# Seventeen-term message sums and first-layer attention values from weighted raw features, in a two-layer GAT and four-step message-passing kernel

## What was changed

Values of layer 0: no state of an edge's end is multiplied by the heads' weights any more. For groups of eight steps VectorE multiplies the 32 raw features of either end by the four softmax weights and adds both ends (128 numbers a step); TensorE turns the result, ScalarE evicts it, TensorE multiplies it by one 128 x 64 matrix (embedding times head weights, formed once in the set-up), and ScalarE evicts the product into `y64`, for this layer in another buffer. The constant part moves into a bias (`W_VB`). The logits stage projects and stores only the far end's state. Messages: the bias product becomes a seventeenth term in the buffer of products, written there by ScalarE, and one sum over seventeen terms writes `y32`; the intermediate sums and the addition go.

```diff
-            turned = r3[:, 2 * T:2 * T + 512].rearrange("p (l f h) -> p l f h", l=2, h=HEADS)
+            turned = r3[:, 2 * T:2 * T + 256].rearrange("p (f h) -> p f h", h=HEADS)
             dve.wait_ge(ld, 48)
-            for l in range(2):
-                for t in range(2):
-                    rows = slice(HF * t, HF * t + HF)
-                    m = v.tensor_copy(turned[rows, l],
-                                      wt[rows, W_XW[l] + 256 * t:W_XW[l] + 256 * t + 256]
-                                      .rearrange("p (h f) -> p f h", h=HEADS))
+            for t in range(2):
+                rows = slice(HF * t, HF * t + HF)
+                m = v.tensor_copy(turned[rows],
+                                  wt[rows, W_XW[1] + 256 * t:W_XW[1] + 256 * t + 256]
+                                  .rearrange("p (h f) -> p f h", h=HEADS))
             m.then_inc(prep_dve, 1)
             dve.wait_ge(prep_dve, 1)
-            for l in range(2):
-                m = v.tensor_copy(wt[:, W_XW[l]:W_XW[l] + 256], turned[:, l].rearrange("p f h -> p (f h)"))
+            v.tensor_copy(wt[:, W_XW[1]:W_XW[1] + 256], turned.rearrange("p f h -> p (f h)"))
...
+            v.tensor_tensor(wt[:, W_VB:W_VB + 1], ps[:, 0, 8:9], dcol(D_BC[0]), ALU.add)
+            v.tensor_copy(wt[:, W_VX:W_VX + HF], ps[:, 6, 0:HF]).then_inc(prep_dve, 1)
+            dve.wait_ge(prep_dve, 5)
+            v.tensor_tensor(wt[:, W_VX:W_VX + HF], wt[:, W_VX:W_VX + HF], ps[:, 7, 0:HF], ALU.add)
...
+            for h in range(HEADS):
+                rows = slice(HF * (h % 2), HF * (h % 2) + HF)
+                first = W_XW[0] + 256 * (h % 2) + HF * h
+                mm(ps[:, 6 + h % 2, 0:HF], h0t[rows, h // 2 * P:h // 2 * P + P], wt[rows, first:first + HF],
+                   start=h < 2, stop=h >= 2)
+            mm(ps[:, 0, 8:9], dv[:, D_WC[0]:D_WC[0] + P], dcol(D_C0), start=True, stop=True)
...
+        y64_of = [x_[:].rearrange("p (f t) -> p f t", t=T) for x_ in (r2, r1)]
+        y64 = y64_of[1]
+        rows64 = r1[:].rearrange("p (t f) -> p t f", f=HF)
...
-                    sp.dma_start(blk(ht_dram[0], b), ht_flat[slot]).then_inc(s_st, 16)
+                    sp.dma_start(blk(h0d_dram, b), ht_flat[slot][:, 0:QB * 256]).then_inc(s_st, 16)
...
-                        rhs = xtb[slot][:, q0 * 256:(q0 + nq) * 256]
+                        rhs = xtb[slot].rearrange("p (q d c) -> p q d c", q=QB, d=2)[:, q0:q0 + nq, 1, :]
                         for h in range(2):
-                            m = mm(ps[:, 2 + 2 * g + h, 0:nq * 256], wt[:, (W_H0A, W_H0B)[h]:(W_H0A, W_H0B)[h] + P],
+                            m = mm(ps[:, 2 + 2 * g + h, 0:nq * P], wt[:, (W_H0A, W_H0B)[h]:(W_H0A, W_H0B)[h] + P],
...
+        def gat_values0():
+
+            sems = phase_sems("v0", "near far u tr ut mm y")
+            s_near, s_far, s_u, s_tr, s_ut, s_mm, s_y = sems
+            phase_over(sems)
+            SPANS = [(t, min(8, T - t)) for t in range(0, T, 8)]
+            G = len(SPANS)
+            mix, own, mix_t = ([r3[:, (2 * i + s) * 1024:(2 * i + s + 1) * 1024] for s in range(2)] for i in range(3))
+
+            def past(eng, done, n):
+                if n > 0:
+                    eng.wait_ge(done, n)
+
+            def pe_(pe):
+                mm, tr = nc.tensor.matmul, nc.tensor.transpose
+
+                def product(g):
+                    t0, n = SPANS[g]
+                    pe.wait_ge(s_ut, g + 1)
+                    past(pe, s_y, g - 1)
+                    for t in range(n):
+                        m = mm(ps[:, 4 + g % 2, t * HF:(t + 1) * HF], mix_t[g % 2][:, t * P:(t + 1) * P],
+                               wt[:, W_VX:W_VX + HF], start=True, stop=True)
+                    m.then_inc(s_mm, 1)
+
+                for g, (t0, n) in enumerate(SPANS):
+                    pe.wait_ge(s_u, g + 1)
+                    past(pe, s_ut, g - 1)
+                    for t in range(n):
+                        w = tr(ps[:, 2 * (g % 2) + t // 4, t % 4 * P:(t % 4 + 1) * P], mix[g % 2][:, t * P:(t + 1) * P],
+                               ident)
+                    w.then_inc(s_tr, 1)
+                    if g:
+                        product(g - 1)
+                product(G - 1)
+
+            def act_(act):
+                a = nc.scalar.activation
+
+                def rows(g):
+                    t0, n = SPANS[g]
+                    act.wait_ge(s_mm, g + 1)
+                    a(y64_of[0][:, :, t0:t0 + n].rearrange("p f t -> p t f"),
+                      ps[:, 4 + g % 2, 0:n * HF].rearrange("p (t f) -> p t f", f=HF), ACT.Identity).then_inc(s_y, 1)
+
+                for g, (t0, n) in enumerate(SPANS):
+                    act.wait_ge(s_tr, g + 1)
+                    past(act, s_mm, g - 1)
+                    a(mix_t[g % 2][:, 0:n * P],
+                      ps[:, 2 * (g % 2):2 * (g % 2) + 2, :].rearrange("p k c -> p (k c)")[:, 0:n * P],
+                      ACT.Identity).then_inc(s_ut, 1)
+                    if g:
+                        rows(g - 1)
+                rows(G - 1)
+
+            def dve_(dve):
+                v = nc.vector
+
+                def weighed(g, buf, d, done):
+                    t0, n = SPANS[g]
+                    v.tensor_tensor(buf[g % 2][:, 0:n * P].rearrange("p (t h f) -> p t h f", h=HEADS, f=XF),
+                                    xg[:, d, t0:t0 + n, :].unsqueeze(2).broadcast_to([P, n, HEADS, XF]),
+                                    alv[:, t0:t0 + n, d, :].unsqueeze(3).broadcast_to([P, n, HEADS, XF]),
+                                    ALU.mult).then_inc(done, 1)
+
+                weighed(0, mix, 0, s_near)
+                weighed(0, own, 1, s_far)
+                for g, (t0, n) in enumerate(SPANS):
+                    if g + 1 < G:
+                        past(dve, s_tr, g)
+                        weighed(g + 1, mix, 0, s_near)
+                    dve.wait_ge(s_near, g + 1)
+                    dve.wait_ge(s_far, g + 1)
+                    v.tensor_tensor(mix[g % 2][:, 0:n * P], mix[g % 2][:, 0:n * P], own[g % 2][:, 0:n * P],
+                                    ALU.add).then_inc(s_u, 1)
+                    if g + 1 < G:
+                        past(dve, s_u, g)
+                        weighed(g + 1, own, 1, s_far)
+
+            return pe_, act_, dve_, sems
...
-                        sp.dma_start(res[u % 2][:, 0:nq * 256].rearrange("p (q h c) -> p q h c", q=nq, h=2),
-                                     ht_dram[0][b].rearrange("p (q h d c) -> p q h d c", q=QB, h=2, d=2)
-                                     [:, q0:q0 + nq, :, 1, :]).then_inc(s_in[u % 2], 16)
+                        sp.dma_start(res[u % 2][:, 0:nq * 256], h0d_dram[b][:, q0 * 256:(q0 + nq) * 256])\
+                            .then_inc(s_in[u % 2], 16)
...
-        msum = work[:, 2 * SB + 1024:2 * SB + 1024 + P]
-        mprod = [alpha[:, 0:1024], work[:, 2 * SB:2 * SB + 1024]]
+        TERMS = BONDF + 1
+        mprod = [x_.rearrange("p (t i k) -> p t i k", t=2, k=TERMS)
+                 for x_ in (alpha[:, 0:64 * TERMS], work[:, 2 * SB:2 * SB + 64 * TERMS])]
...
+            if m or b or q:
+                pe.wait_ge(mg_b, PB * EB * m + PB * b + 2 * q)
+            mm(ps[:, 7, 0:P], lhs, vb, start=True, stop=True).then_inc(mg_v, 1)
             for r in range(2):
                 pe.wait_ge(mg_pr, PB * EB * m + PB * b + 2 * q + r + 1)
                 for j in range(2):
                     t = mm(ps[:, 3 + 2 * r + j, :], lhs, uw4[:, 2 * r + j, :], start=True, stop=True)
                 t.then_inc(mg_mm, 1)
-            pe.wait_ge(mg_y, QB * EB * m + QB * b + q + 1)
-            mm(ps[:, 7, 0:P], lhs, vb, start=True, stop=True).then_inc(mg_v, 1)
+
+        def msg_act_group(act, m, b, q):
+            act.wait_ge(mg_v, QB * EB * m + QB * b + q + 1)
+            for r in range(2):
+                if m or b or q:
+                    act.wait_ge(mg_rd, PB * EB * m + PB * b + 2 * q + r - 1)
+                nc.scalar.activation(mprod[r][:, :, :, BONDF],
+                                     ps[:, 7, 64 * r:64 * r + 64].rearrange("p (t i) -> p t i", t=2),
+                                     ACT.Identity).then_inc(mg_b, 1)
 
         def msg_dve_group(dve, m, b, q):
             v = nc.vector
             w = PB * EB * m + PB * b + 2 * q
-            u = QB * EB * m + QB * b + q
             for r in range(2):
                 dve.wait_ge(mg_mm, w + r + 1)
+                if m or b or q:
+                    dve.wait_ge(mg_rd, w + r - 1)
                 v.tensor_tensor(
-                    mprod[r].rearrange("p (t i k) -> p t i k", t=2, k=BONDF),
+                    mprod[r][:, :, :, 0:BONDF],
                     ps[:, 3 + 2 * r:5 + 2 * r, :].rearrange("p t (i k) -> p t i k", k=BONDF),
                     bondv[:, bass.ds(b * BT + 4 * q + 2 * r, 2), :].unsqueeze(2)
                     .broadcast_to([P, 2, XF, BONDF]), ALU.mult).then_inc(mg_pr, 1)
             for r in range(2):
```

(103 more changed lines are left out.)

## The computation

```python
# GAT, N = 100000, E = 25000, H = 4 heads, C = 64; the input x has 32 features
h = x @ node_W.T + node_b + (drone_feat @ drone_W.T + drone_b)[batch]
for W, a_s, a_d, cb, g, lb in layers:                 # two layers
    xh = (h @ W.T).reshape(N, H, C)
    alpha_s = jnp.sum(xh * a_src[None], axis=-1)
    alpha_d = jnp.sum(xh * a_dst[None], axis=-1)
    e = jax.nn.leaky_relu(alpha_s[src] + alpha_d[dst], NEG_SLOPE)
    ...
    alpha = ex / (s[dst] + 1e-16)                      # softmax over a node's edges and itself
    out = jax.ops.segment_sum(xh[src] * alpha[:, :, None], dst, num_segments=N)
    conv = jnp.mean(out, axis=1) + b
    h = h + jax.nn.relu(_layer_norm(conv, g, lb))
...
# message passing, 32 features, 16 bond features, 4 steps
edge_mats = (bond_features @ W_bond + b_bond).reshape(-1, d, d)
for _ in range(STEPS):
    msg = jnp.einsum('eij,ej->ei', edge_mats, h[nbr])
    agg = jax.ops.segment_sum(msg, dst, num_segments=n_atoms)
    h = _gru_cell(agg, h, W_ih, W_hh, b_ih, b_hh)
```

## Baseline

| what | value |
|---|---|
| time, median of 3 runs | 5084.49 us (5081.98 to 5084.51) |
| the profiled execution: its time, its span | 5081.7 us, 5079.6 us |
| busy over the span: PE, DVE, POOL, ACT | 74%, 70%, 62%, 32% |
| granted TensorE clock, mean | 0.858 |
| chain that ended last: DVE, PE, POOL, issue | 37%, 26%, 15%, 14% |
| 950 to 1064 us (logits, layer 0): PE, DVE, ACT busy, clock | 88.0, 3.7, 39.1 us, 0.80 |
| 1064 to 1110 us (softmax): DVE busy | 38.9 us |
| 1110 to 1353 us (values, layer 0): PE, DVE busy, clock | 181.1, 223.4 us, 0.60 |
| first scan over `y64` in the chain that ended last, start | 1366.7 us |
| 3194 to 3450 us (first messages): PE, DVE, ACT, POOL busy | 210.0, 239.1, 6.4, 161.4 us |
| 3576 to 3910 us (a stage of GRU and messages): the same | 268.9, 299.0, 29.1, 199.3 us |

### Profiler output for the unedited kernel

One profiled execution on the slowest core, in us unless ns is written; L12 is line 12 of the kernel. 1 busy time (PEld: TensorE's weight loads), 2 busy tenths in 40 slices (PEclk: granted clock), 3 DMA queues, 4 the chain that ended last, 5 costly groups with the idle time before them and its releaser, 6 DMA issues.

```text
span 5079.6 us, 40473 instructions
## 1 busy us (share of the span) xinstructions
PE 3739.8 (74%) x11390; PEld 1899.4 (37%) x11390; DVE 3565.5 (70%) x4357; ACT 1623.2 (32%) x2298; POOL 3138.4 (62%) x3159
## 2 busy tenths in 40 slices
PE   2699999747578872675788887787887888788650
PEld 2344444424243362442334333333333433333330
DVE  6666666159977713997577777798789689789840
ACT  0366666210066620003566665102111210311130
POOL 0477777774067777722777777763772775477176
PEclk9999999666589955567899998998998999899875
DMA  2122333432031153101211111301541551253000
GB/s 58 44 93 90 105 105 97 139 127 77 22 128 54 48 166 97 54 33 57 63 44 50 38 29 26 46 4 35 35 38 37 31 31 33 37 38 36 31 12 12
DMA packets 227191, 292.02 MB, mean 57 GB/s; under 512 B 93044, under 2 KB 160852, under 8 KB 222692
## 3 DMA queue, kind: packets, MB, share of 16 engines
q1 hardware_dynamic: 125460, 237.58, 13.9%
q0 software_dynamic: 101584, 52.75, 11.9%
HBM read 118.72 MB, written 139.27 MB: 51 GB/s over the span
## 4 chain that ended last, share of the span: by engine, by line
DVE 37%; PE 26%; POOL 15%; issue 14%; ACT 6%; DMA 2%; DVEq 1%; SPq 0%; ACTq 0%; POOLq 0%
PE ps L557 9%; DVE r L1778 8%; POOL r L2479 7%; POOL h_tab L2461 4%; POOL out L2461 4%; DVE alpha L1771 3%; DVE r L1171 3%; PE ps L1760 2%; DVE r L1209 2%; DVE stage L1180 2%; DVE r L1771 2%; DVE r L1695 2%; DVE r L1672 2%; PE ps L1157 2%; ACT r L1625 1%
## 5 line engine op out<-in xcount | busy, mean ns | idle before, releaser
L2479 POOL DMA_INDIRECT r<-agg_tab,small x588 | 569.3, 968 | 449.1 <-SPq L1884 251.7
L1760 PE MATMUL ps<-l,stage 128*128 128x512 f32 x1176 | 560.7, 621 | 108.9 <-DVE alpha L1771 108.9
L2453 POOL DMA_INDIRECT r<-x_tab,small x392 | 399.6, 1019 | 129.8 <-issue 128.4
L2479 POOL DMA_INDIRECT r<-x_in,small x392 | 397.6, 1014 | 127.2 <-issue 124.9
L1157 PE MATMUL ps<-wt,r 64*128 64x256 f32 x1568 | 362.6, 612 | 149.3 <-DVE stage L1180 125.9
L1546 PE MATMUL ps<-r,wt 128*128 128x512 f32 x496 | 293.4, 675 | 136.7 <-ACT r L1617 135.4
L2461 POOL DMA_INDIRECT h_tab<-r,small x196 | 208.7, 1065 | 261.6 <-ACTq L1359 199.4
L1760 PEld LDWEIGHTS ps<-l,stage 128*128 128x128 f32 x1176 | 224.1, 197 | 382.1 <-issue 250.1
L2461 POOL DMA_INDIRECT x_tab<-r,small x196 | 202.7, 1034 | 221.1 <-ACTq L1366 159.3
L1157 PEld LDWEIGHTS ps<-wt,r 64*128 64x128 f32 x1568 | 214.7, 294 | 295.9 <-DVE stage L1180 238.9
L1668 DVE TENSOR_TENSOR r<-r 128x512 f32<-128x512 f32 x248 | 172.0, 694 | 190.9 <-ACT r L1608 190.3
(11 more groups left out here) (368 smaller groups left out, 8642.3 us busy)
## 6 DMA issues: line engine op xcount, KB each, us to landing
h_tab<-r SPq DMA_DIRECT2D x49, 512.0 KB, 3.7
ht_dram<-r SPq DMA_DIRECT2D x14, 1792.0 KB, 6.1
r<-ht_dram SPq DMA_DIRECT2D x14, 1792.0 KB, 7.5
r<-x_in SPq DMA_DIRECT2D x49, 256.0 KB, 2.9
x_tab<-stage SPq DMA_DIRECT2D x49, 256.0 KB, 3.9
x1d_tab<-stage SPq DMA_DIRECT2D x49, 256.0 KB, 4.2
stage<-r SPq DMA_DIRECT2D x14, 896.0 KB, 4.9
r<-x1d_tab SPq DMA_DIRECT2D x49, 256.0 KB, 2.7
```

What stands on the lines that cost most here:

```text
L1760: t = mm(ps[:, 3 + 2 * r + j, :], lhs, uw4[:, 2 * r + j, :], start=True, stop=True)
L2453: nc.gpsimd.indirect_dma_start(rows(t), None, table, bass.IndirectOffsetOnAxis(ap=index(t), axis=0)).then_inc(done, 16)
L2479: nc.gpsimd.indirect_dma_start(rows(t), None, table, bass.IndirectOffsetOnAxis(ap=index(t), axis=0)).then_inc((got_even, got_odd)[t // BT ...
```

## Timing with the edit

The kernel now needs 4.2% less time.

The changed kernel takes 4868.35 us (4864.22 to 4870.69, 4 runs) against 5084.46 us before: ratio 0.9575, 95% interval 0.9559 to 0.9592, or 216 us less.

The account below looks back on a forecast made before the run. VectorE was taken to bound both places, with the payload gather as a second floor in layer 0. 5084 - 120 (layer 0) - 52 (messages), less 2 us of set-up given back: about 4914 us, range 4875 to 4960.

Parts of the forecast that it names:

- the step that failed: Message groups of four steps: VectorE durations summed to 5.2 us, 0.24 us less after the change, 47 us over 196 groups.
- the 5 us for the waits: Messages: dropped waits around the removed VectorE addition may give 5 us more, beside the 47 us over 196 groups.
- let the payload gather, and not the engines, end the values stage: Layer 0: flags need the payload gather landed and stored, so the scan begins near 1243 instead of 1366.7, about 120 us.
- start its last row at 1221: Layer 0, payload gather: its last row starts at 1221 us; about 8 us for landing and store follow.
- 13 us for the flags: Layer 0, before the scan: building the other sort order's flags on VectorE takes 13 us, as before.
- where the prediction had 92: Layer 0 values stage: 25 groups of three 1024-element VectorE operations at 1.22 us each, 92 us.
- The prediction's way to a slower kernel: ScalarE's copies hold each message group 1 us (+149), value groups run engine after engine (+20): 5253 us; slower 0.03.
- as the prediction allowed: Logits before layer 0's values lose half a projection, so the values stage may end earlier than near 1225 us.
- The message term: Message groups: 47 us from VectorE's shorter work plus 5 us from dropped waits, 52 us.
- the layer-0 term: First layer's value stage up to its scan: about 120 us gained, however fast the engines are.

## Review

### Why the predicted gain was too small

The change gained 216 us where 170 were forecast: 116 in the messages and 101 in layer 0. Nearly all of the miss lies in the messages.

**Messages, the step that failed.** The prediction took a message group of four steps as a sum of VectorE's durations: 0.38 us off for the addition that goes, 2 x 0.07 on for the longer sums, and 5 us in all 196 groups for the waits around the addition, together 52 us. The messages gave 116 us; the kernel before with the message part alone took 4972.16 us, ratio 0.9771, also 116 us less. The term that failed is the 5 us for the waits. In the first message stage the old addition started 1.32 us after the sum it waited for, where neighbours without an open wait start 1.13 apart, and the next group, which waited for the addition, started 0.41 us after it. That is 0.19 + 0.41 = 0.60 us off and 2 x 0.06 on, 0.48 a group, or 94 us over 196 groups; in the later stages it was more.

Changed kernels with parts of the old end put back on VectorE show what it is made of. An addition of the same 128 x 128 elements without any wait cost 45 us (51 in the trace), less than 196 x 0.38 = 74. A wait for the second sum, with no work added, cost 58 us (0.13 us a group in the first stage, 0.32 to 0.35 in the loops of the later ones). The addition with the waits on both sides cost 100 us (91 by the medians, 93 in the trace), so the waits around it cost 42 to 55 us, about ten times the 5 of the prediction. The main cause of the message gain is thus shown on VectorE: the addition's slot and its waits went.

What is left of some 140 us (the 116, and an estimated 24 that the longer sums give back, 196 x 0.12) was not tried in a run: 40 us, or 47 by the trace. VectorE's timelines show it at the addition too. The addition put back took 0.29 us instead of 0.38, and in the later stages it started 1.31 us after the second sum and the next instruction of the message loop 0.45 us after it, where the kernel before has 1.41 and 0.54 (medians). The way from the first product to the second, which would grow if TensorE's products came late, is 1.14 us in both, and VectorE's idle time ahead of the first products that ends with TensorE is 28.9 us over the kernel before and 41.7 us over the changed one. So the traces show no part of TensorE's changed order, but no run took that order alone.

On this the Trainium skill, "VectorE: DVE Perf Modes", section "The DRAIN you can't avoid", reports a chain of copies that took as long with a semaphore after each as with one after the last only. Here the trace disagrees: one wait on an instruction's own result lengthened the group from 4.65 to 4.78 us.

**Layer 0, right in its mechanism, 19 us too large.** The prediction let the payload gather, and not the engines, end the values stage. It does: VectorE was done with the values at 1210 us, and the scan began at 1266.1, behind the gather's last start (1249.9), its landing (2.2 us), its store (5.9 us) and the flags of the second sort order (1258.5 to 1266.1). With the building of these flags moved to a later stage, off the gather, the scan began at 1211.2; the whole kernel gained 25 us from that, as the gather then ran on beside the scans. Two terms were wrong. The prediction let the gather start its last row at 1221, as before; it came 28.5 us later, and 27.0 of these were lost during the values stage. And it took 13 us for the flags, which take 7.5 to 7.6 us in both kernels (1359.1 to 1366.7 before), so a part of the error cancelled by luck. The gain was 101 us instead of 120.

Why the gather got slower is argued from the traces. VectorE's old products read one operand from PSUM and its old sums have one operand; the 86 gathers in that stage took 0.94 us on average, as alone. The new products and additions read two SBUF operands; of the 51 gathers beside them 23 took 1.9 us or more, and 6.6-us scans, also with two, go with gathers of 6.3 to 7.3 us. In the softmax of the kernel before, gathers that started beside operations of 128 x 784 elements with two SBUF operands took up to 1.86 us, four beside the reciprocal, with one, 0.94 or 0.95. But a kernel with the softmax weights in PSUM for 16 of 25 groups, which leaves only the additions with two SBUF operands there, took 4863.52 us, no gain beyond the noise: still one gather a group was long. So the cause is not isolated.

The Trainium skill, "SBUF — State Buffer", section "SBUF: two separate sides", names a port that would do it: VectorE and GpSimd share one pair of SBUF ports, and a VectorE operation with two SBUF inputs can hold it for its whole length against a GpSimd operation that reads SBUF. The gathers of 1.97 us beside 1.22-us operations and of 6.28 us beside scans agree. Nine gathers of 0.94 us that began beside products with two SBUF operands are not explained by it.

**What went as said.** VectorE spent 89.8 us in the values stage where the prediction had 92. The prediction's way to a slower kernel, ScalarE's new copies holding each message group by 1 us, did not come about: the copies take 0.28 us, and VectorE had no idle time before the sums that need them. The logits, with half their projection gone, did not get shorter as the prediction allowed; the gather, which ends later, hides that.

**Sum.** 101 from layer 0 and 116 from the messages make 217; 120 and 52 were predicted. The message term was short by 64, the layer-0 term long by 19.

### What to carry to other kernels

Price a small instruction on a busy queue by start-to-start times in the timeline, with the waits on both sides of it, not by its duration: here 0.60 us in straight code for one of 0.38. When a stage that VectorE bounds stops reading PSUM, look at whether GpSimd's gathers get slower meanwhile, as they did here, and at whether such a gather is the next thing that the stage waits for.

### What the runs showed of the hardware

- GpSimd's indirect gathers (0.94 us) and VectorE's operations on two SBUF operands fell into step: two gathers per group of 3.55 us, one of them 1.97 us long. With the softmax weights in PSUM, so that two of three operations in 16 of 25 groups read one SBUF operand only, still one gather a group took about 1.9 us, and the time did not change beyond the noise (4863.52 us, 4868.35 without).
- With half the projection left out, the logits stage did not get shorter: the granted clock was 0.50, the level of 1.2 GHz, where it had been 0.80 on average before, and PE was busy 99.2 us instead of 88.0. Windows of the kernel before, then after (us; busy us of PE, PEld, DVE, ACT, POOL; clock; DMA share, GB/s):

```profile
950.00:1064.00 114.00, 87.97 (x367) 57.65 (x365) 3.67 (x8) 39.14 (x51) 84.75 (x90) 0.80 0.59 218
```

```profile
950.00:1070.00 120.00, 99.19 (x363) 82.54 (x362) 3.55 (x7) 29.22 (x51) 89.22 (x96) 0.50 0.44 153
```
